# Normalization statistics made in the stage before, attention fronts of two batches interleaved, first feed-forward unrolled, in a four-layer transformer on one core

## The diff under test

The statistics of the first eight tiles (four batches, `CARRIED`) are made in the stage that last writes x, and kept in one set of small tiles shared by all stages; the other eight tiles' statistics are made in the stage that needs them, after the first four batches are normalized. Two of the four operations of each Newton step of the inverse square root are merged into others. The attention fronts of batches 0 and 1 are interleaved, queries ahead of keys, and in attention 2 and 3 VectorE splits the queries of the first two batches, which GpSimd did. The first feed-forward is unrolled over the batches, each of its weights has a semaphore of its own, its first two tiles' statistics come first by themselves, and the later statistics stand in VectorE's stream after batch 0 and batch 6.

```diff
+CARRIED = 4
+def tile_stats(dve, st, X, work, first, end):
     ...
+    # bn_stats and bn_aggr of the tiles, as before
+def deviations(dve, st, work, first, end):
+    stats, mv, ve, y, u = work
+    ve, y, u = ve[:, first:end], y[:, first:end], u[:, first:end]
+    st.step(dve.tensor_scalar(ve, mv[:, first:end, 1], LN_EPS, None, ALU.add))
+    rsqrt(st, dve, ve, y, u)
+def norm_some(dve, st, X, work, first, end):
+    tile_stats(dve, st, X, work, first, end)
+    deviations(dve, st, work, first, end)
 # rsqrt, each of three rounds
-        steps.step(dve.tensor_tensor(u, y, y, ALU.mult))
-        steps.step(dve.tensor_tensor(u, u, ve, ALU.mult))
-        steps.step(dve.tensor_scalar(u, u, -0.5, 1.5, ALU.mult, ALU.add))
-        steps.step(dve.tensor_tensor(y, y, u, ALU.mult))
+        st.step(dve.tensor_tensor(u, y, y, ALU.mult))
+        st.step(dve.scalar_tensor_tensor(u, u, -0.5, ve, ALU.mult, ALU.mult))
+        st.step(dve.scalar_tensor_tensor(y, u, 1.5, y, ALU.add, ALU.mult))
...
 # feed-forward 0, VectorE (TensorE: range(B) in place of Fori, a wait per weight on first use)
-            norm_stats(dve, first, X, work)
-            normalize(dve, X, 0, work, xn, xn_ready)
-            dve.wait_ge(weights, 16 * 7)
-            with dve.Fori(0, B - 1) as b:
-                turn(b, False)
-            turn(B - 1, True)
+            norm_some(dve, st, X, work, 0, TT)
+            normal(dve, X, work, 0, xn, xn_ready)
+            norm_some(dve, st, X, work, TT, CARRIED * TT)
+            for b in range(B):
                 ...
+                if b == 0:
+                    norm_some(dve, st, X, work, CARRIED * TT, B * TT)
+                if b == B - 2:
+                    tile_stats(dve, st, X, work, 0, CARRIED * TT)
+                    deviations(dve, st, work, 0, CARRIED * TT)
...
 # attention
+    PROLOGUE = {1: [(0, "xT"), (0, "qp"), (0, "kvp"), (1, "xT"), (0, "sc"), (1, "qp"), (0, "ohT"), (1, "sc"), (0, "mkv"),
+                    (1, "kvp"), (1, "ohT"), (1, "mkv")],
+                2: [(0, "xT"), (0, "qp"), (0, "kp"), (1, "xT"), (1, "qp"), (1, "kp")],
+                3: [(0, "xT"), (0, "qp"), (0, "kp"), (1, "xT"), (1, "qp"), (1, "kp"), (0, "v"), (1, "v")]}[layer]
+    Q_BY_VECTOR = 0 if shared_kv else 2
...
 # attention, VectorE
-            for b in (0, 1):
-                norm_some(dve, st, X, work, b * TT, b * TT + TT)
-                if b:
-                    wait_filled(dve, 0, "xT")
-                normalize(dve, X, b * TT, work, xn, xn_ready)
-                for name in FRONT:
-                    front(b, name)
-            norm_some(dve, st, X, work, 2 * TT, B * TT)
+            for b, name in PROLOGUE:
+                if name == "xT":
+                    if b:
+                        wait_filled(dve, b - 1, "xT")
+                    normal(dve, X, work, b, xn, xn_ready)
+                front(b, name)
+                if name == "qp" and b < Q_BY_VECTOR:
+                    split_q(b)
+            norm_some(dve, st, X, work, CARRIED * TT, B * TT)
             for i in range(16):
                 row_max(0, i)
...
                             add_out(b - 1)
+                            if b - 1 < CARRIED:
+                                wait_emptied(dve, b - 1, "pr")
+                                tile_stats(dve, st, X, work, (b - 1) * TT, b * TT)
+                    if b == B and s == 0:
+                        deviations(dve, st, work, 0, CARRIED * TT)
...
 # feed-forward 1 to 3, VectorE
-            norm_some(dve, st, X, work, 0, 2 * TT)
-            for b in range(2):
-                normal(b)
-            norm_some(dve, st, X, work, 2 * TT, N)
-            for b in range(2, B):
-                normal(b)
+            for b in range(B):
+                if b == CARRIED:
+                    norm_some(dve, st, X, work, CARRIED * TT, N)
+                normal(dve, X, work, b, ...)
...
 # feed-forward 1, where y is added to x, VectorE (feed-forward 2: tile_stats after each of batches 0 to 3, deviations after batch 4)
+                if (b, groups) == (4, (0, 1)):
+                    dve.wait_ge(s["y_added"], n)
+                    tile_stats(dve, st, X, work, 0, CARRIED * TT)
+                if (b, groups) == (6, (0, 1)):
+                    deviations(dve, st, work, 0, CARRIED * TT)
```

More of the change, by code:

```diff
@@ L18 @@
 LN_EPS = 1e-5
[L21 to L46, removed]
@@ L49, in bc @@
 def bc(ap, shape):
     return ap.to_broadcast(shape)
[L54 to L74, removed]
@@ L88, with rsqrt @@
-NORM_STEPS = 1 + 1 + 1 + 2 + 12
+def rsqrt(st, dve, ve, y, u):
+    st.step(dve.tensor_scalar(y.bitcast(I32), ve.bitcast(I32), 1, None, ALU.arith_shift_right))
+    st.step(dve.tensor_scalar(y.bitcast(I32), y.bitcast(I32), -1.0, float(0x5F3759DF), ALU.mult, ALU.add))
+    for _ in range(3):
+        st.step(dve.tensor_tensor(u, y, y, ALU.mult))
+        st.step(dve.scalar_tensor_tensor(u, u, -0.5, ve, ALU.mult, ALU.mult))
+        st.step(dve.scalar_tensor_tensor(y, u, 1.5, y, ALU.add, ALU.mult))
@@ L102, in turn_tokens @@
     return last
[L105 to L142, removed]
 class Space:
@@ L209, in turn_x, with logits, up, shared_out @@
                 pe.wait_ge(xn_ready, b + 1)
-                turn_tokens(pe, bank[0], xn, ident).then_inc(xt_turned, 1)
-            def turn(b, last):
+                turn_tokens(pe, PS[:, 0, :], xn, ident).then_inc(xt_turned, 1)
+            def logits(b):
                 pe.wait_ge(xt_ready, b + 1)
+                if b == 0:
+                    pe.wait_ge(gate_loaded, 32)
                 for t in range(TT):
                     for k in range(KD):
-                        mm = pe.matmul(lg_ps[:, t, :], xT[:, k, t * P:(t + 1) * P], wg[:, k, :],
-                                       start=(k == 0), stop=(k == KD - 1))
+                        mm = pe.matmul(lg_ps[:, t, :], xT[:, k, t * P:(t + 1) * P], wg[:, k, :], start=(k == 0), stop=(k == KD - 1))
                 mm.then_inc(logits_done, 1)
[L219 to L230, removed]
+            def up(b, which):
+                if b == 0:
+                    pe.wait_ge(in_loaded[which], 16)
+                if which == 1 and b:
+                    pe.wait_ge(part_used, b * PARTS)
+                for n in range(4):
+                    for k in range(KD):
+                        mm = pe.matmul(PS[:, 2 + 2 * which + n // 2, (n % 2) * S:(n % 2) * S + S],
+                                       w_in[which][:, k, n * P:(n + 1) * P], xT[:, k, :], start=(k == 0), stop=(k == KD - 1))
+                mm.then_inc(up_done, 1)
+            def shared_out(b):
+                if b == 0:
+                    pe.wait_ge(out_loaded, 16)
                 pe.wait_ge(hidden_ready, b * 2 + 1)
@@ L233, in turn, with parts @@
                     for k in range(KD):
-                        mm = pe.matmul(bank[6][:, t * D:(t + 1) * D], hT[:, 0, k * S + t * P:k * S + t * P + P],
+                        mm = pe.matmul(PS[:, 6, t * D:(t + 1) * D], hT[:, 0, k * S + t * P:k * S + t * P + P],
                                        w_out[:, k, :], start=(k == 0), stop=(k == KD - 1))
                 mm.then_inc(shared_done, 1)
+            def parts(b):
+                if b == 0:
+                    pe.wait_ge(w2_loaded, 16 * KD)
                 pe.wait_ge(hidden_ready, b * 2 + 2)
@@ L240, in turn @@
                     if g >= 3:
-                        pe.wait_ge(part_used, b * PARTS + g - 1)
+                        pe.wait_ge(part_used, b * PARTS + g - 2)
                     for k in range(KD):
-                        mm = pe.matmul(RING[g % 3][:, :], hT[:, 1, k * S + t * P:k * S + t * P + P],
+                        mm = pe.matmul(PS[:, RING[g % 3], :], hT[:, 1, k * S + t * P:k * S + t * P + P],
                                        w2[:, k, pair * 2 * D:(pair + 1) * 2 * D], start=(k == 0), stop=(k == KD - 1))
                     mm.then_inc(part_done, 1)
-            pe.wait_ge(weights, 16 * 7)
             turn_x(0)
-            with pe.Fori(0, B - 1) as b:
-                turn(b, False)
-            turn(B - 1, True)
+            for b in range(B):
+                logits(b)
+                for which in range(2):
+                    up(b, which)
+                if b + 1 < B:
+                    turn_x(b + 1)
+                shared_out(b)
+                parts(b)
         @block.scalar
         def _(act):
-            with act.Fori(0, B) as b:
+            for b in range(B):
                 act.wait_ge(xt_turned, b + 1)
-                act.activation(xT[:, :, :].rearrange("p k s -> p (k s)"), bank[0][:, :], ACT.Copy).then_inc(xt_ready, 1)
+                act.activation(xT[:, :, :].rearrange("p k s -> p (k s)"), PS[:, 0, :], ACT.Copy).then_inc(xt_ready, 1)
                 act.wait_ge(z_ready, b + 1)
@@ L261, in _, with route @@
                     act.wait_ge(up_done, b * 2 + which + 1)
-                    act.activation(gate[:, which, :], bank[2 + 2 * which][:, :], ACT.Silu).then_inc(silu_ready, 1)
```

(135 more changed lines are left out.)

81 lines of the change are left out of this document (36 added, 45 removed).

## What the kernel has to compute

```python
# x: 8 x 256 x 256 (batch, tokens, features), ctx: the same shape
x = x + mlstm(layernorm(x), ctx, ...)        # stage 1
x = x + ffn0(layernorm(x), ...)              # stage 2: shared branch + 8 experts, each computed densely
x = x + xattn1(layernorm(x), ctx, ...)       # stage 3: 16 heads of 16; keys: the ctx row with the best score
x = x + ffn1(layernorm(x), ...)              # stage 4: top-32 tokens per expert, attention among them
x = x + xattn2(ctx, layernorm(x), ctx, ...)  # stage 5: 16 heads, k = ctx @ Wk + bk, v = ctx
x = x + ffn2(layernorm(x), ...)              # stage 6: top-2 of 16 experts with a capacity
x = x + xattn3(layernorm(x), ctx, ...)       # stage 7: 16 heads, k and v projected from ctx
x = x + ffn3(layernorm(x), ...)              # stage 8: top-2 of 16 experts
# layernorm(x) = (x - mean) / sqrt(var + 1e-5) over the 256 features of a token
```

## Baseline

| | |
|---|---|
| time, median of 3 executions | 2001.37 us (1993.92 to 2002.96) |
| the profiled execution: its own time, its span in the trace | 2010.49 us, 2008.8 us |
| busy PE, VectorE (DVE), ScalarE (ACT), GpSimd (POOL) | 76%, 54%, 32%, 29% |
| granted clock of TensorE, mean of the span | 0.842 of full |
| first statistics of attention 1, feed-forward 1, attention 2, attention 3 start at | 659.27, 963.62, 1103.24, 1499.20 us |
| stretch 660 to 714 us (fronts of attention 1): PE busy, granted clock | 27.58 of 54 us, 0.60 |
| stretch 714 to 958 us (pipeline of attention 1): PE busy, DVE busy, granted clock | 191.81 and 132.38 of 244 us, 0.88 |
| stretch 437 to 660 us (feed-forward 0): PE busy, granted clock | 205.05 of 223 us, 0.94 |

### One profiled run, no edit

One profiled execution on the slowest core, in us unless ns is written; L12 is line 12 of the kernel. 1 busy time (PEld: TensorE's weight loads), 2 busy tenths in 40 slices (PEclk: granted clock), 3 DMA queues, 4 the chain that ended last, 5 costly groups with the idle time before them and its releaser, 6 DMA issues. The chain is left out here.

```text
span 2008.8 us, 28721 instructions
## 1 busy us (share of the span) xinstructions
PE 1534.9 (76%) x10400; PEld 1064.8 (53%) x10400; DVE 1078.3 (54%) x2682; ACT 644.9 (32%) x1209; POOL 587.6 (29%) x656
## 2 busy tenths in 40 slices
PE   5767767639999567878599588867985888658995
PEld 4555646635556334554487355545663555455552
DVE  6767648754445364564535756647326566462222
ACT  4443345211111013435133155532411454411331
POOL 7777777000000211220010444200003433003552
PEclk9886777559999668999599699987996899957997
DMA  6444447020000221311300555320205544071225
GB/s 182 126 131 139 117 121 191 26 68 0 0 0 0 51 36 28 51 35 19 111 1 2 115 109 102 75 64 1 62 28 98 96 96 96 26 269 50 80 79 165
DMA packets 145301, 152.94 MB, mean 76 GB/s; under 512 B 18539, under 2 KB 126100, under 8 KB 142100
## 3 DMA queue, kind: packets, MB, share of 16 engines
q1 hardware_dynamic: 128276, 105.05, 22.5%
q0 software_dynamic: 16896, 46.16, 7.9%
HBM read 123.87 MB, written 26.54 MB: 75 GB/s over the span
## 5 line engine op out<-in xcount | busy, mean ns | idle before, releaser
L823 ACT ACTIVATE a_probs<-banks 128x512 f32<-128x512 f32 x384 | 219.1, 600 | 238.2 <-PE banks L697 232.8
L1754 POOL DMA_INDIRECT m_rows<-in_L_xattn_rpe,m_idx x258 | 267.4, 1037 | 80.1 <-issue 77.1
L898 DVE TENSOR_REDUCE a_row_max<-banks 128x2 f32<-128x512 f32 x384 | 239.4, 683 | 95.4 <-PE banks L676 94.6
L676 PE MATMUL banks<-a_k_stack,a_q_stack 96*128 96x256 bf16 x768 | 148.1, 303 | 68.0 <-DVE a_row_max L898 29.0
L586 POOL MEMSET a_v<- 128x1536 f32 (+1 forms) x3 | 2.9, 979 | 589.7 <-POOLq L162 589.7
L697 PE MATMUL banks<-a_q_stack,a_k_stack 99*128 99x256 bf16 x768 | 141.8, 280 | 17.0 <-DMA a_q_stack<-a_neg_max_parts 14.9
L1845 PE MATMUL banks<-all_ident,m_rows 128*128 128x128 f32 x516 | 90.1, 331 | 77.8 <-DMA m_rows<-in_L_xattn_rpe,m_idx 76.3
L676 PEld LDWEIGHTS banks<-a_k_stack,a_q_stack 96*128 96x128 bf16 x768 | 61.5, 103 | 146.3 <-DVE a_row_max L898 76.4
L1845 PEld LDWEIGHTS banks<-all_ident,m_rows 128*128 128x128 f32 x516 | 73.8, 174 | 88.4 <-DMA m_rows<-in_L_xattn_rpe,m_idx 85.2
L1983 ACT ACTIVATE m_rowsT<-banks 128x1024 f32<-128x1024 f32 (+2 forms) x66 | 66.4, 1006 | 147.7 <-PE banks L1845 147.7
L717 PE MATMUL banks<-a_probs,a_v 128*32 128x256 f32 x1536 | 110.6, 408 | 2.1 <-ACT a_probs L823 2.1
(11 more groups left out here) (413 smaller groups left out, 3155.1 us busy)
## 6 DMA issues: line engine op xcount, KB each, us to landing
m_decay<-m_neg_running_max SPq DMA_DIRECT2D x24, 512.0 KB, 6.1
a_k_stack<-a_k_parts_dram SPq DMA_DIRECT2D x96, 128.0 KB, 4.5
a_q_parts_dram<-a_q_parts SPq DMA_DIRECT2D x24, 384.0 KB, 2.7
a_q_stack<-a_q_parts_dram SPq DMA_DIRECT2D x64, 128.0 KB, 5.1
f_w_w<-in_L_ffn_w SPq DMA_DIRECT2D x32, 256.0 KB, 5.1
a_k_parts_dram<-a_k_parts SPq DMA_DIRECT2D x16, 384.0 KB, 2.7
a_q_stack<-a_q_parts_dram SPq DMA_DIRECT2D x16, 384.0 KB, 4.7
m_rows<-in_L_xattn_rpe,m_idx POOLq DMA_INDIRECT x258
```

Source lines behind the costliest of these rows:

```text
L676: mm = pe.matmul(ps[:, j * S:(j + 1) * S], Q[b % BUFS][0:ROWS, h + j, t * P:(t + 1) * P], K[b % BUFS][0:ROWS, 0 if shared_kv else h + j, : ...
L823: act.activation(probs[:, h % 8, :, :].rearrange("p m s -> p (m s)"), PS[:, n % RING0, :], ACT.Exp).then_inc(exp_done, 1)
L898: dve.tensor_reduce(MX[:, t, h:h + 2], bank(b, ("A", i)).rearrange("p (h m) -> p h m", h=2), AX.X, ALU.max).then_inc(emptied(b, ("A", i)), 1)
L1754: pool.indirect_dma_start(out=rows[:, i % RING, j, :], out_offset=None, in_=io["L0_xattn_rpe"], in_offset=bass.IndirectOffsetOnAxis(ap=idx ...
```

## A guess before measuring

TensorE was taken to bound the pipelines, and chains of VectorE statistics, projection, split and stacking the stage starts. Terms: 19 + 5 + 12 + 19 + 1 - 8 = 48 us gained, predicting 1955 us, range 1938 to 1977.

## Timing with the edit

Faster: a run takes 2.4% less time than it did.

The changed kernel takes 1956.78 us (median of 4 executions, 1955.56 to 1957.63) against 2002.16 us before, a ratio on record of 0.9757 with a 95% interval of 0.9731 to 0.9783 (the two medians alone give 0.9773, inside that interval). It is 45 us faster; 1955 us was forecast.

The account below looks back on a forecast made before the run.

Parts of the forecast that it names:

- Attention 1, front 19 us shorter: Start of attention 1: fewer statistics and overlapping fronts put the first row maximum 36 us after the start, 19 us gained.
- Attention 2, 5 us: Start of attention 2, 31.1 us and ended by TensorE's wait for stacking: with keys now second, 5 us gained.
- Attention 3, 12 us: Start of attention 3, 41.7 us and ended by statistics: 12 us gained.
- Feed-forwards 1 to 3, 19 us in all: Starts of feed-forward 1, 2 and 3: 8 of 16 tiles' statistics made earlier, about 6 us each, 19 us gained.
- Feed-forward 0, a start 9 us sooner and 4 us lost at each of two places, net 1: Feed-forward 0: a wait per weight starts TensorE 9 us sooner; statistics ahead of routing batches 1 and 7 lose 4 each.
- 8 us paid back inside pipelines, for statistics of the next stage made there: Statistics of about 1 us, four times per attention pipeline, ahead of row maxima, and some in feed-forward 1: 8 us lost.
- The slower outcome that I named: Statistics inside pipelines stall TensorE and keep its clock lower, 4 us at 12 places, giving 2015 us; chance of slower 0.03.

## Looking back

### Why the prediction was right, and where its terms were off

**The main cause of the gain is that half of the statistics of x no longer stand at the starts of the stages.** With all of them put back into the stages that use them, and everything else of the change kept, the kernel takes 1986.2 us where the changed one takes 1957; that is 1.5% of the kernel before, or about 29 of the 45 us. With the attention fronts (the work ahead of a stage's first row maxima) put back one after the other, their query splits back on GpSimd and the statistics still carried, it takes 1963.6 us: 6 or 7 us, at the edge of the noise. With both put back, 1987.0 us: the rewritten first feed-forward (unrolled, a wait per weight, fewer waits in VectorE's routing) and the shorter inverse square root account for 20 us (2007 to 1987; 13 to 27 by the interval of its ratio to the kernel before) by themselves. The stages show 5.9 us of it in feed-forward 0, 6.8 in the other three and 4.4 at the start of attention 3; the two parts were not run apart. The forecast gave them little: a net 1 us in feed-forward 0 and a part of attention 1's 19. The three do not add up, because they share waits: with the statistics back in their stages, VectorE's last block of them holds the row maxima of attention 2 and 3, and interleaving the fronts shows no gain.

The forecast was a sum of starts read from the order of time, less what statistics would cost elsewhere: 48 us (from 2001.4 us that is 1953.4, put on record as 1955), and 45 were measured. The path is right; that the number is this close is in part luck. The terms miss in both directions, and by the stages of the profiled pair they come to 53. Its steps:

- *Attention 1, front 19 us shorter.* Right in kind, 21.95 measured (54.62 to 32.67 us from the stage's start to its first row maximum). Interleaving gives 9.5 us of it, seen by undoing it alone.
- *Attention 2, 5 us.* Wrong: 31.1 us before, 31.9 after. I had read that TensorE waits for stacked operands there and took a sooner and reordered front for a gain. Queries and keys each go to DRAM and back through one queue, one after the other, and the second to come back sets the start. Before, the scores waited for queries, 14.19 us; now they wait for keys, 8.29 us. TensorE's first scores before:

```profile
1133.66 9.25 PE L676 MATMUL banks<-a_k_stack,a_q_stack 96*128 96x256 bf16 x32 [14.19 <-DMA a_q_stack<-a_q_parts_dram]
```

  Going first is no gain where both are needed, and the statistics were not on this path: with keys first the front takes 31 us whether statistics stand in it or not (30.7 and 31.0 us).
- *Attention 3, 12 us.* Right in kind, 9.1 measured. There the statistics did end the front (41.7 us), and the block of 8 tiles that is left still does, at 32.5.
- *Feed-forwards 1 to 3, 19 us in all.* Too small: 27.5 (7.3, 10.35, 9.8). I had priced VectorE's last normalization, 5.5 us sooner in feed-forward 1. The stretch up to the routing is really TensorE's: it has 20 us of turning and logits (20.3 in feed-forward 3 before, 20.1 after), at the lower clock level (granted 0.50 while it works), in both kernels, and before it waited twice for VectorE inside it. With the statistics put back 21.9 of the 27.5 us are lost again, near the 19; the other 5.6 stay without them. In feed-forward 3 before:

```profile
1757.20 1.94 PE L101 MATMUL banks<-all_ident,f_rows_and_slots 128*128 128x128 f32 x8 [7.44 <-DVE f_rows_and_slots L2464]
...
1766.48 1.11 PE L101 MATMUL banks<-all_ident,f_rows_and_slots 128*128 128x128 f32 x4 [5.62 <-DVE f_rows_and_slots L2464]
```

and after, where its work runs on without a gap:

```profile
1708.10 1.97 PE L46 MATMUL banks<-all_ident,f_rows_and_slots 128*128 128x128 f32 x8 [3.50 <-DMA f_w_gate<-in_L_ffn_w_gate]
1709.90 1.89 PE L2277 MATMUL banks<-f_w_gate,f_xT 128*128 128x16 f32 x8
1711.63 1.09 PE L46 MATMUL banks<-all_ident,f_rows_and_slots 128*128 128x128 f32 x4
```

  Routing began 31.7 us after the start of that stage before and 21.9 us after it now.
- *Feed-forward 0, a start 9 us sooner and 4 us lost at each of two places, net 1.* TensorE starts 4.2 us into the stage instead of 13.4, and the net is 2.5 us. Taking the statistics for the next stage out of the last batch but one gives back 3.5 us, so that place was priced about right. The other was not tried apart; in the trace of the changed kernel, batch 1 there takes 29.8 us from one turn of TensorE to the next where the batches behind it take 27.7, so it cost about 2 us and not 4.
- *8 us paid back inside pipelines, for statistics of the next stage made there.* Too small. The net over the three attention pipelines of the profiled pair is 6.8 us, but that hides gains: with no statistics made in them they are 15.0 us shorter (1.5, 8.8 and 4.8), and with the statistics moved to a place where VectorE idles the whole kernel is 17 us faster. I put it down to row maxima that wait; TensorE's wait for them is 1.38 us in passes 3 to 6 of attention 2 in either kernel (a pass being the stretch from one split of the row maxima to the next, one per batch). What waits longer is the normalization of a later batch, which stands behind the statistics in VectorE's stream and for which TensorE stops in its fixed order. TensorE's wait for it, in the changed kernel and in the one with the statistics moved to the last pass but one:

```profile
1190.91 0.66 PE L46 MATMUL banks<-all_ident,a_xn 128*128 128x128 f32 x4 [1.75 <-DVE a_xn L303]
```

```profile
1186.29 0.66 PE L46 MATMUL banks<-all_ident,a_xn 128*128 128x128 f32 x4 [1.21 <-DVE a_xn L303]
```

  The 0.54 us between them are what a pass with statistics and full clock is longer, 24.34 against 23.80 us. The larger part is the clock. TensorE in one pass of the changed kernel, in stretches of 3 us (stretch, length, busy, granted clock, DMA share, GB/s):

```profile
1179.00:1182.00 3.00, 3.00 (x24) 0.55 0.76 158
...
1188.00:1191.00 3.00, 1.25 (x11) 1.00 0.00 0
1191.00:1194.00 3.00, 2.90 (x24) 0.66 0.57 156
1194.00:1197.00 3.00, 3.00 (x23) 0.77 1.04 156
1197.00:1200.00 3.00, 2.68 (x20) 1.00 0.66 82
```

  Behind a stretch with 1.25 of 3 us busy the granted clock averages 0.66 and 0.77 in the next two stretches, so part of them ran at the level of 1.2 GHz in place of 2.4. The same pass had fallen once before, to 0.55, behind the wait of 1.38 us for row maxima, and its 172 matmuls take 23.0 us in place of 20.16. Of the 2.3 us that it is longer than the pass before it, about 0.9 lie behind the first fall and 1.5 behind the second. The pass before it has the same two waits, and the clock stays up:

```profile
1163.00:1166.00 3.00, 1.25 (x12) 1.00 0.04 10
1166.00:1169.00 3.00, 2.90 (x33) 1.00 0.45 127
```

  So what decides which passes fall is open. The slower outcome that I named, with 4 us lost at each of 12 places in the attention pipelines, had this mechanism and too large a size: a pass loses 0.5 us, or 2.9 where the clock falls. With the statistics where VectorE is idle, in the last pass but one, the kernel took 1940.67 us, 17 us under the changed kernel on the same chip, so this payback was real and avoidable.

The Trainium skill, "TensorE: Matmul & The Clock Gate", section "HAM oscillation — how this bites in real kernels", describes a loop whose waits between bursts make each burst begin at the lower rate. The trace agrees in part: with waits for VectorE in the place of its wait for DMA, the same matmuls took 23.0 us behind some of them, but 20.16 behind others of the same length.

### What to carry to other kernels

Work at the head of a stage can be moved to the end of the one before, where an engine idles, but place it by its stream: what comes next on that engine, and who waits for it. Here the same eight tiles of statistics cost nothing to speak of in the pass where VectorE had run out of row maxima (the last stretch of attention 2 takes 30.7 us with them there and 30.7 before the change), and the kernel was 17 us slower with them spread ahead of normalizations, and no faster than that with them ahead of the last division (1956.6 us). And look at which of two operands arrives last before putting either first.

### What the runs showed of the hardware

In passes 3 to 6 of attention 2, over the eight profiled executions, TensorE's granted clock was below 1.00 in 6 of 12 passes of the kernels that make statistics there, where each pass has one wait for VectorE of 1.38 us and one of 1.75, and in 4 of 20 of the others, where the second is 1.21. Three of these four were in one execution, and passes with the same waits came out either way.

In feed-forward 3 of the changed kernel TensorE was busy for all of the 20.11 us from 1708.10 on, with transposes and with logits of 16 columns, and its granted clock was 0.50 from start to end.

Some small VectorE instructions slowed down sixfold beside GpSimd's splits. In attention 3 before the change, in order of time:

```profile
1514.26 1.15 POOL L351 TENSOR_TENSOR a_q_rest<-a_qT,a_q_parts 128x512 f32<-128x512 f32 x1
...
1514.44 0.99 DVE L344 TENSOR_SCALAR a_ln_ve<-a_ln_mv 128x2 f32<-128x2 f32 x1
...
1515.47 0.17 DVE L79 TENSOR_SCALAR a_ln_rstd<-a_ln_ve 128x2 int32<-128x2 int32 x1
```

The 128x2 instruction of 0.17 us took 0.99 and ended with GpSimd's at 1515.4 us; the whole chain for batch 1 took 9.6 us (1513.38 to 1523.01) where that for batch 0 took 4.3. The Trainium skill, "SBUF — State Buffer", section "SBUF: two separate sides", says that a GpSimd instruction and a VectorE instruction that uses both ports, or reads two inputs from SBUF, contend for a shared pair of ports under an exclusive lock held for a whole instruction, so that the loser waits. These rows fit it; the trace does not show in which mode the 128x2 instruction ran, and no run here took the splits away to show it alone.
